# Accumulating the experts' rows into the output by indirect DMA in place of gathering and combining them

**Trace summary.** How to read it: one execution, slowest core, us unless ns; L and a number is a source line. 1 busy time by engine, 2 the same in 40 slices (tenths; PEclk the granted TensorE clock), 3 DMA queues, 4 the chain that set the end, 5 groups by cost and what they waited for, 6 DMA issues and landing times.

```text
span 1834.0 us, 38453 instructions
## 1 busy us (share of the span) xinstructions
PE 1715.0 (94%) x13578; PEld 1410.4 (77%) x13579; DVE 983.3 (54%) x2670; ACT 837.5 (46%) x1477; POOL 1060.3 (58%) x787
## 2 busy tenths in 40 slices
PE   8999999999999999999999878899999999999990
PEld 7677777777777777777777657799999989898980
DVE  3566676676667667666765764332332433424324
ACT  4355455455454555555555454333334443534420
POOL 2345565565565556556556476556546665866864
PEclk9999999999999999999999959999999999999995
DMA  6221223123123222312312225534534553644545
GB/s 211 83 65 57 88 72 100 46 72 108 37 84 96 72 74 72 99 47 72 108 38 85 103 75 192 167 126 150 169 123 150 177 185 127 217 143 169 190 114 174
DMA packets 103291, 208.07 MB, mean 113 GB/s; under 512 B 11368, under 2 KB 62248, under 8 KB 102508
## 3 DMA queue, kind: packets, MB, share of 16 engines
q1 hardware_dynamic: 90220, 173.53, 29.2%
q0 software_dynamic: 10880, 28.34, 4.9%
q10 hardware_dynamic: 2048, 4.33, 0.7%
HBM read 148.60 MB, written 57.54 MB: 112 GB/s over the span
## 4 chain that ended last, share of the span: by engine, by line
PE 77%; issue 6%; DVE 6%; ACT 5%; DMA 2%; POOL 2%; SPq 1%; DVEq 0%; ACTq 0%; POOLq 0%
PE ph L1399 18%; PE py L1412 6%; PE py L1411 6%; PE py L1413 6%; PE pa L388 4%; PE psc L486 4%; PE po L501 4%; PE pa L390 4%; PE pa L389 4%; ACT prob L722 4%; PE pa L380 3%; PE pt L521 3%; PE pa L381 2%; PE pa L382 2%; PE pt L438 2%
## 5 line engine op out<-in xcount | busy, mean ns | idle before, releaser
L1459 POOL TENSOR_TENSOR wl<-wraw,wh 128x1024 fp32r<-128x1024 f32 x172 | 408.8, 2397 | 151.4 <-ACT wh L1436 138.0
L1449 DVE CAST hh<-ph 128x384 fp32r<-128x384 f32 (+1 forms) x176 | 96.0, 546 | 399.8 <-ACT ph L1428 399.2
L722 ACT ACTIVATE prob<-prob,mkey 122x400 f32<-122x400 f32 x384 | 217.9, 620 | 188.7 <-DVE prob L856 188.3
L1156 POOL TENSOR_TENSOR acc<-prob 122x800 f32<-122x800 f32 x64 | 121.6, 1900 | 281.2 <-ACT prob L722 281.2
L1428 ACT ACTIVATE ph<-ph,b 128x384 f32<-128x384 f32 (+1 forms) x176 | 96.0, 545 | 363.8 <-PE ph L1399 363.8
L1399 PE MATMUL ph<-xh,wh 128*128 128x384 f32 (+1 forms) x704 | 225.8, 321 | 10.5 <-issue 7.5
L1399 PE MATMUL ph<-xh,wl 128*128 128x384 f32 (+1 forms) x704 | 224.8, 319 | 0.0
L1399 PE MATMUL ph<-xl,wh 128*128 128x384 f32 (+1 forms) x704 | 224.2, 319 | 0.0
L380 PE MATMUL pa<-ch,wkh 128*128 128x366 f32 x512 | 190.4, 372 | 14.4 <-DVE kl L866 10.4
L856 DVE TENSOR_TENSOR prob<-psc,shift 122x400 f32<-122x400 f32 x256 | 134.6, 567 | 110.7 <-PE po L501 100.1
L1411 PE MATMUL py<-wh,hh 128*128 128x512 f32 x464 | 184.1, 397 | 0.0
(11 more groups left out here) (197 smaller groups left out, 3895.9 us busy)
## 6 DMA issues: line engine op xcount, KB each, us to landing
wraw<-in_W SPq DMA_DIRECT2D x176, 512.0 KB, 4.5
expert_slots<-zero SPq DMA_DIRECT2D x32, 1024.0 KB, 9.7
craw<-in_ctx SPq DMA_DIRECT2D x16, 732.0 KB, 6.2
craw<-in_ctx SPq DMA_DIRECT2D x16, 712.0 KB, 5.4
xr<-expert_slots SPq DMA_DIRECT2D x10, 768.0 KB
expert_slots<-y POOLq DMA_DIRECT2D x7, 768.0 KB, 4.0
xn<-in_x SPq DMA_DIRECT2D x16, 200.0 KB
x<-in_x SPq DMA_DIRECT2D x16, 200.0 KB
```

The costliest lines, as they stand in the source:

```text
L722: act.activation(prob[0:KT, t, :], prob[0:KT, t, :], ACT.Exp, bias=mkey[:, bass.ds(NT * b + t, 1)], scale=SCALE).then_inc(p_ready, 1)
L1459: pool.tensor_tensor(wl[j % RING][:, :, :], wraw[(j // 2) % RAW][:, :, j % 2, :], f32(wh[j % RING][:, :, :]), ALU.subtract).then_inc(e_lo, 1)
```

**Timings so far.**

- Time, median of 3 runs (lowest to highest): 1837.35 us (1834.02 to 1839.43)
- The profiled execution's own time / its span: 1835.55 us / 1834.0 us
- Granted TensorE clock, mean, as a share of full speed: 0.968
- TensorE matmul / weight load, busy: 1715.0 us (94%) / 1410.4 us (77%)
- VectorE, ScalarE, GpSimd, busy: 983.3 us (54%), 837.5 us (46%), 1060.3 us (58%)
- Chain of waits, shares by engine: PE 77%, issue 6%, DVE 6%, ACT 5%, DMA 2%, POOL 2%
- DMA moved / read from HBM / written: 208.07 MB / 148.60 MB / 57.54 MB

**Computes.**

```python
x = x + jnp.tanh(g_xattn[0]) * _L0_xattn_ref(_layernorm(x), ctx, ctx, mask, ...)
x = x + jnp.tanh(g_ffn[0]) * _L0_ffn_ref(_layernorm(x), W1, b1, W2, b2, Wr, br)
...
xf = x.reshape(-1, D)                              # the normalised rows, [1600, 512]
logits = xf @ Wr + br
topv, _ = lax.top_k(logits, TOPK)                  # TOPK = 2 of E = 8
masked = jnp.where(logits >= topv[:, TOPK - 1:TOPK], logits, -jnp.inf)
weights = jax.nn.softmax(masked, axis=-1)
h = jax.nn.gelu(jnp.einsum('td,edh->eth', xf, W1) + b1[:, None, :], approximate=False)
expert_out = jnp.einsum('eth,ehd->etd', h, W2) + b2[:, None, :]
out = jnp.einsum('etd,te->td', expert_out, weights)
```

**Patch.** A row of slots is 528 instead of 512 elements wide: behind the normalised row it carries the token's number (from 1; a cleared slot holds 0) and its eight gated weights. The rows after attention are written to the output itself. VectorE reads the numbers in the middle of a unit and makes the target rows of them (an empty slot gets one of 384 spare rows behind the output). At a unit's end it adds the bias and multiplies by the weight block by block (128 rows), and GpSimd adds each block to the output with one accumulating indirect DMA. The store to the slots, both gathers, the combination and the output stores are gone, and so is the reduction of the weights in each batch. The handling of ties is changed alike and is left out below.

```diff
-PLACES = 8
+ROWW = D + 16
...
-        xn2 = sb("xn2", [LQ, D])
+        xn2 = sb("xn2", [LQ, ROWW])
...
+            sp.dma_start(A["out"][B * LQ:B * LQ + SLOTS, :].rearrange("(p n) d -> p n d", p=P)[:, :, 0:D // 2],
+                         A["zero"][:, 0:D // 2].unsqueeze(1).broadcast_to([P, NS, D // 2])).then_inc(spare_out, 16)
+            sp.dma_start(A["out"][B * LQ:B * LQ + SLOTS, :].rearrange("(p n) d -> p n d", p=P)[:, :, D // 2:D],
+                         A["zero"][:, 0:D // 2].unsqueeze(1).broadcast_to([P, NS, D // 2])).then_inc(spare_out, 16)
             clear_slots(0)
...
-                s.link(dve.tensor_scalar(wgt[:, :], we[:, :], wsum[:, :], tg[0:LQ, 1:2], ALU.mult, ALU.mult))
+                s.link(dve.tensor_scalar(xn2[:, D:D + 1], tok[:, :], float(LQ * prev), None, ALU.add))
+                s.link(dve.tensor_scalar(xn2[:, D + 1:D + 1 + E], we[:, :], wsum[:, :], tg[0:LQ, 1:2], ALU.mult, ALU.mult))
...
-                dve.tensor_tensor(skv[:, :, :], sk[:, :, :], wgt[:, :].unsqueeze(1).broadcast_to([LQ, E, E]),
-                                  ALU.mult).then_inc(idx_ready, 1)
-                dve.wait_ge(idx_ready, 4 * prev + 3)
-                dve.tensor_reduce(A["w_all"][:, bass.ds(E * prev, E)], skv[:, :, :], AX.X, ALU.add).then_inc(idx_ready, 1)
-                dve.wait_ge(idx_ready, 4 * prev + 4)
+                dve.wait_ge(idx_ready, 2 * prev + 2)
...
-                pool.dma_start(A["x1_d"][bass.ds(b, 1)].rearrange("b l d -> (b l) d"), x1[:, :]).then_inc(x1_out, 16)
-                pool.wait_ge(ln2_done, b + 1)
-                alone(pool, A["passed"])
-                pool.dma_start(A["xn2_d"][bass.ds(b, 1)].rearrange("b l d -> (b l) d"), xn2[:, :]).then_inc(xn2_out, 16)
+                pool.dma_start(A["out"][LQ * b:LQ * (b + 1), :], x1[:, :]).then_inc(x1_out, 16)
...
+                pool.dma_start(A["xn2_d"][bass.ds(b, 1)].rearrange("b l d -> (b l) d"), xn2[:, :]).then_inc(xn2_out, 16)
...
+        C_LO, C_W2, C_XS, C_GELU, C_HLO, C_YC, C_YO = 2 * RAW, RING, 2, 2, 2, NS, 16
...
-                pe.wait_ge(y_copied, C_YC + u)
+                pe.wait_ge(y_copied, C_YC + NS * u)
...
                     sp.wait_ge(xt_ready, DC * (n + 2))
                     alone(sp, A["passed"])
+                    sp.wait_ge(ids_taken, n + 2)
+                    alone(sp, A["passed"])
                     load_rows(entry(sp, T_ROW, n + 1, E * ROWS - SLOTS))
...
-            def add_bias(u, e):
+            def take_ids(u, e):
+
+                n = columns(u) // P
+                dve.wait_ge(xr_in, 16 * NS * (u + 1))
+                dve.wait_ge(y_out, C_YO + 16 * NS * u)
+                ids = xr[:, 0:n, D:D + 1].rearrange("p s o -> p (s o)")
+                dve.scalar_tensor_tensor(out=to_f[:, 0:n], in0=ids, scalar=0.0, in1=spare[:, 0:n],
+                                         op0=ALU.is_equal, op1=ALU.mult).then_inc(id_step, 1)
+                dve.wait_ge(id_step, 2 * u + 1)
+                alone(dve, A["passed"])
+                dve.scalar_tensor_tensor(out=to_f[:, 0:n], in0=ids, scalar=-1.0, in1=to_f[:, 0:n],
+                                         op0=ALU.add, op1=ALU.add).then_inc(id_step, 1)
+                dve.tensor_copy(share[:, 0:n], xr[:, 0:n, bass.ds(e + (D + 1), 1)].rearrange("p s o -> p (s o)"))
+                dve.wait_ge(id_step, 2 * u + 2)
+                dve.tensor_copy(to[:, 0:n], to_f[:, 0:n]).then_inc(ids_taken, 1)
+
+            def finish(u, e):
 
                 dve.wait_ge(w2_done, C_W2 + NJ * u + NJ)
-                dve.wait_ge(y_out, C_YO + 16 * u)
+                dve.wait_ge(y_out, C_YO + 16 * NS * u)
                 dve.wait_ge(b2_in, 32)
+                dve.wait_ge(ids_taken, u + 1)
                 n = columns(u) // P
-                dve.tensor_tensor(y[:, 0:n, :], py[:, 0:n, :],
-                                  b2[:, bass.ds(e * D, D)].unsqueeze(1).broadcast_to([P, n, D]),
-                                  ALU.add).then_inc(y_copied, 1)
+
+                def count(k):
+                    return NS - n + 1 if k == n - 1 else 1
+
+                def biased(k):
+                    dve.tensor_tensor(y[:, k, :], py[:, k, :], b2[:, bass.ds(e * D, D)], ALU.add).then_inc(y_copied, count(k))
+
+                def weighted(k):
+                    dve.wait_ge(y_copied, C_YC + NS * u + k + 1)
+                    alone(dve, A["passed"])
+                    dve.tensor_scalar(y[:, k, :], y[:, k, :], share[:, k:k + 1], None, ALU.mult).then_inc(y_ready, count(k))
+
+                biased(0)
+                for k in range(1, n):
+                    biased(k)
+                    weighted(k - 1)
+                weighted(n - 1)
 
             def body(n, size):
                 u, e = n + 1, entry(dve, T_EXPERT, n, E - 1)
                 more = following(dve, n)
                 for j in range(NJ):
                     split_h(dve, u, j)
+                    if j == 5:
+                        take_ids(u, e)
                 with dve.If(more > 0):
                     for c in range(DC):
                         x_low(dve, u + 1, c)
-                add_bias(u, e)
+                finish(u, e)
 
             dve.wait_ge(table_ready, 1)
             dve.memset(py[:, NS - 1, :], 0.0)
             for j in range(6, NJ):
                 split_h(dve, 0, j)
+                if j == 8:
+                    take_ids(0, 0)
             for c in range(DC):
                 x_low(dve, 1, c)
-            add_bias(0, 0)
+            finish(0, 0)
             over_units(dve, body)
-
-            dve.wait_ge(res_in, 16 * RAW)
-            dve.wait_ge(first_in, 16 * B)
-            with dve.Fori(0, B // PLACES) as i:
-                with dve.Fori(0, PLACES) as k:
-                    b = PLACES * i + k
-                    row = y0[:, bass.ds(b, 1), :].rearrange("p b d -> p (b d)")
-                    dve.scalar_tensor_tensor(out=row, in0=row, scalar=w_all[:, bass.ds(E * b, 1)],
-                                             in1=own[:, bass.ds(b, 1), :].rearrange("p b d -> p (b d)"),
-                                             op0=ALU.mult, op1=ALU.add).then_inc(pair_step, 1)
-                for k in range(PLACES):
-                    b = PLACES * i + k
-                    dve.wait_ge(pair_in[k], 16 * i + 16)
-                    dve.wait_ge(pair_step, b + 1)
-                    dve.scalar_tensor_tensor(out=y1[k], in0=y1[k], scalar=w_all[:, bass.ds(E * b + 1, 1)],
-                                             in1=y0[:, bass.ds(b, 1), :].rearrange("p b d -> p (b d)"),
-                                             op0=ALU.mult, op1=ALU.add).then_inc(pair_done, 1)
...
-            def gather(dst, b, rank, arrived):
-
-                pool.indirect_dma_start(dst, None, A["slots"],
-                                        bass.IndirectOffsetOnAxis(ap=i_all[:, E * b + rank:E * b + rank + 1], axis=0),
-                                        bounds_check=E * ROWS - 1, oob_is_err=False).then_inc(arrived, 16)
-
-            def store(row, k):
-
-                pool.dma_start(A["slots"][bass.ds(row, k * P), :].rearrange("(s p) d -> p s d", p=P),
-                               y[:, 0:k, :]).then_inc(y_out, 16)
+            def add_rows(u, blocks):
+
+                for k in range(blocks):
+                    pool.wait_ge(y_ready, NS * u + k + 1)
+                    alone(pool, A["passed"])
+                    pool.indirect_dma_start(A["out"], bass.IndirectOffsetOnAxis(ap=to[:, k:k + 1], axis=0), y[:, k, :], None,
+                                            bounds_check=B * LQ + SLOTS - 1, oob_is_err=True,
+                                            compute_op=ALU.add).then_inc(y_out, 16 * (NS - k if k == blocks - 1 else 1))
 
             def unit(n, size):
                 u = n + 1
-                more, row = following(pool, n), entry(pool, T_ROW, n, E * ROWS - SLOTS)
+                more = following(pool, n)
                 for j in range(AHEAD, NJ):
                     low(pool, u, j)
-                    if j % 3 == 0:
-
-                        with pool.If(more < 1):
-                            if j == 6:
-                                pool.wait_ge(y_out, C_YO + 16 * u)
-                                alone(pool, A["passed"])
-                            for b in range(B // 4 * (j // 3 - 2), B // 4 * (j // 3 - 1)):
-                                gather(y0[:, b, :], b, 0, first_in)
                 with pool.If(more > 0):
                     for j in range(AHEAD):
                         low(pool, u + 1, j)
 
-                pool.wait_ge(y_copied, C_YC + u + 1)
-                alone(pool, A["passed"])
-                by_size(pool, n, size, lambda n, k: store(row, k))
+                by_size(pool, n, size, lambda n, k: add_rows(n + 1, k))
...
+            pool.wait_ge(A["x1_out"], 16 * B)
+            pool.wait_ge(A["spare_out"], 32)
+            with pool.If(tie < 1):
+                add_rows(0, FIRST // P)
```

(115 more changed lines are left out.)

7 lines of the change are left out of this document (3 added, 4 removed).

**Effect.** The edit cost 1.3% of the run time.

The changed kernel takes 1858.95 us (median of four runs, 1854.78 to 1866.79), the kernel before 1836.94 us beside it: a ratio of 1.0126, 95% interval 1.0107 to 1.0145. It is slower by about 22 us, where 30 us less was forecast. The profiled execution, the slowest of the four, took 1866.79 us with a span of 1865.1 us.

What follows compares the result with a forecast made beforehand. TensorE was taken as busy almost throughout, so the stretch behind its last matmul counts: a gain of about 33 us there, less 3 us at the unit boundaries, gave 1807 us, range 1798 to 1818.

Steps and rivals of the forecast that it cites:

- The tail: Behind TensorE's last matmul: about 49 us would become 13 to 20 us, a gain of about 33 us.
- Reading the identifiers and the wider rows should stay hidden: Reading token numbers and handling wider rows would run behind other work, with no time put down for it.
- The dropped weight reduction repays a few tenths a batch: In each batch, leaving out the weight reduction would give back a few tenths of a us, mostly off the path.
- The boundaries of units: At ten unit boundaries GpSimd returns to weight remainders some 3 us later: 0 to 1 us each, together 3 us lost.
- The way to the other side that was named: Accumulating transfers over 20 us make VectorE stall TensorE some 6 us per boundary: about 1865 us; chance of slower 0.04.

**Why the prediction was wrong.**

**The main cause.** The change put VectorE instructions on two or three elements a partition, all operands in SBUF, where GpSimd was at work on long two-input instructions: the remainders that the split of the fp32 weights leaves, 2.4 us each. The small instructions waited for these, for up to 12.1 us, and VectorE's splits and TensorE stood behind them. With their operands spread over SBUF and PSUM, and one 0.2 us instruction of the attention phase moved, the changed kernel took 1819.51 instead of 1858.95 us without any work taken away. That is 39.4 us, against the 22 us by which the change made the kernel slower.

**The tail: right in its amount, partly by luck.** Forecast was 13 to 20 us behind the last matmul instead of 49; it is 17.5 us, a gain of 31.9. Its terms were off to both sides. The accumulating DMAs land 5.2 us after their issue (the last one 5.5), where the plain scatter took 3.5 us and 7 to 10.5 us had been allowed. Against that, GpSimd's closing drain of 5.26 us stands behind the last landing, and the sum had no such term; in the kernel before GpSimd's drain (10.79 us from 1820.6) ran while the last batches were combined and stored. One issue holds GpSimd for 1.56 us, against 0.72 to 0.82 us for the store it replaced.

**"Reading the identifiers and the wider rows should stay hidden": the step that failed.** The forecast put the reading of the token numbers at nothing, without a row for it. It is four instructions that take about 0.15 us each when nothing holds them, and VectorE has 3 us to spare at each hidden chunk of a unit of 384 rows. But an instruction's place was not free: the first of the four lasted 12.1 us in the first unit of the expert phase, 8.0 to 11.9 us in the three later units of 256 rows and 2.28 us in the seven of 384. These stretches hold most of the 63 us by which the last matmul came later in the profiled execution: 13.6 us up to the first unit's bias and 34.9 us in the three units of 256 rows, of which 10.0 us stay when the waits are removed. The same kind of instruction, put alone into the kernel before, cost 8.6 us: it waited 12.04 us in the first unit, but only 0.6 us in a unit of 256 rows. Why the wait there is so much longer in the changed kernel is not settled; GpSimd's remainders follow each other without a break in both. The other half of the step held: wider rows, larger clears and changed stores cost the attention phase nothing that shows once the token numbers were written later (1095.94 us to its last residual addition, 1096.76 before the change).

**"The dropped weight reduction repays a few tenths a batch": the wrong sign.** The step had the two instructions that go, and not the place of the one that comes in. This one, of 0.15 us, stands ahead of a selection product (a VectorE product of 100x64 elements in the router's choice of slots) and brought it behind the start of GpSimd's instruction for the remainder of the context, 3.4 us long; 0.18 us had been the margin. In half of the batches the product lasted 3.42 instead of 0.23 us. By the profiled executions the attention phase lost 12.0 us (7.7 us in another execution with the same attention code); writing the token numbers a quarter of a batch later brought its last residual addition back from 1108.77 to 1095.94 us, and the median down by 7.3 us.

The rule is in the Trainium skill, "SBUF — State Buffer", section "SBUF: two separate sides": VectorE and GpSimd share a pair of SBUF ports under an exclusive lock, which a VectorE instruction needs if it has two SBUF inputs or runs in a mode that uses both ports. The trace agrees on which instructions wait: 12.11 us with two inputs in SBUF, 0.15 us with one of them in PSUM. The Trainium skill has the lock held for one whole instruction; here the wait went beyond that, through several of GpSimd's instructions of 2.4 us each. The Trainium skill, "VectorE: DVE Perf Modes", section "Mode 2×_2P — use both read ports for one tensor", adds that an instruction with a single source can take both ports if its operands lie in SBUF, and not with PSUM; here the copy of two weights from SBUF to SBUF waited 11.71 us, and as an addition with a zero operand in PSUM the same transfer took 0.15 us.

**The boundaries of units: sized too small, and the first to be waited for was VectorE.** Forecast were 3 us over ten boundaries, because GpSimd would issue three DMAs and come back to the remainders some 3 us later. It comes back 7.33 us after the start of the bias behind a unit of 384 rows, where it took 5.84 us, and 5.46 instead of 5.68 us behind a unit of 256. With the waits above removed, the ten units behind the first still take 12.9 us more than before in the profiled execution (626.27 us from first to last bias before, 639.20 us then), of which the three units of 256 rows hold 10.0 us (149.94 against 139.93). At their start TensorE stands 2.4 us for VectorE, whose end of a unit, bias and weight block by block, is longer. With the bias in one addition and no weighting the kernel took 7.7 us less by the medians (1.9 us in the spans of the profiled executions), and TensorE stood 1.9 us for GpSimd's remainders instead. So the forecast of 1807 us (1798 to 1818) would have been missed a little even without the waits, at 1819.51 us.

**The way to the other side that was named, 1865 us through accumulating transfers of over 20 us, came near in time and not in cause.** That 1858.95 us lies near it is chance. The transfers took 5.2 us, and VectorE's wait for them in the middle of a unit cost nothing once the instructions behind it no longer waited for GpSimd: with the semaphores unchanged the kernel took 1819.51 us.

How the marks stand in the profiled executions, with the waits removed in the last column:

| | before | the change | no waits |
|---|---|---|---|
| last residual addition starts | 1096.76 | 1108.77 | 1097.68 |
| bias of the first unit starts | 1158.46 | 1184.02 | 1159.85 |
| last matmul ends | 1784.58 | 1847.59 | 1798.90 |
| from there to the end of the span | 49.4 | 17.5 | 17.6 |
| span | 1834.0 | 1865.1 | 1816.5 |

**What to carry to other kernels.**

Before a VectorE instruction is called hidden because it is short, look at what GpSimd does at that time and where the operands lie: with all of them in SBUF it may last as long as GpSimd's instruction, or a run of them. An operand in PSUM was a cheap way out here, and a wait that is taken from one instruction may only pass to the next of that kind, so go through all of them. In a trace the sign is a tiny instruction of 2 to 12 us that ends together with one of GpSimd's; it shows as busy time and not as a wait.

**What the runs showed of the hardware that was not expected.**

VectorE did not get its turn between two of GpSimd's instructions as a matter of course. In the first unit it waited through a run of remainders of 2.4 us each, 12.11, 12.04 and 11.71 us in three kernels, and ended with the run; in the kernel before with the instruction added it got in after 0.59 us in a unit of 256 rows although fourteen remainders ran one after the other. One difference shows: in the units of 256 rows of the changed kernel the remainders around the long wait are recorded at 2.8 us each, 2.36 us apart, so each begins before the one ahead of it has ended; in that other kernel they are 2.40 us. But in the first unit they are 2.4 us in both and the wait is 12 us in both. What decides this was not tried and stays open.

A margin of 0.18 us between two engines was worth 12 us in the profiled execution (16 batches; in 8 of them the product waited): the selection product started at 174.66 us ahead of GpSimd's instruction at 174.84 us before, and both started at 175.18 us after.

GpSimd's closing drain lasted 5.26 us behind the last landing in all six kernels that end with its accumulating DMAs. A tail that ends on GpSimd's DMAs has this time behind their landing here.
